# Building the score stacks of an attention block by transfers within SBUF, 16 rows each

**Trace summary.** The page is one execution under the profiler, slowest core; times in us unless marked ns, Lnnn a source line. Parts: engine busy times, 40 slices in busy tenths (PEclk is TensorE's granted clock), DMA queues, the critical chain, the costliest instruction groups (busy, mean ns, idle before and its releaser), DMA issues. The chain is left out here.

```text
span 2130.2 us, 40526 instructions
## 1 busy us (share of the span) xinstructions
PE 1736.4 (82%) x11404; PEld 1083.6 (51%) x11404; DVE 1344.9 (63%) x2818; ACT 1043.4 (49%) x1877; POOL 872.0 (41%) x1104
## 2 busy tenths in 40 slices
PE   2678888988989889988999888512999899999940
PEld 1333344444444444444444444312888788888840
DVE  5566978887888887888888777541333233333328
ACT  1145556566566655656656556421444344444425
POOL 3001111233333423423423313463666566666648
PEclk9578889899999998989989889555999999999975
DMA  5445644545456455455554453432588676667648
GB/s 161 128 116 161 182 136 117 153 117 144 121 130 160 103 135 149 112 132 144 124 141 115 107 129 117 139 109 41 101 162 163 108 103 105 100 99 103 105 84 272
DMA packets 247661, 273.13 MB, mean 128 GB/s; under 512 B 121905, under 2 KB 185393, under 8 KB 247409
## 3 DMA queue, kind: packets, MB, share of 16 engines
q1 hardware_dynamic: 177024, 154.81, 31.0%
q0 software_dynamic: 45040, 87.33, 19.2%
q10 hardware_dynamic: 25472, 29.36, 4.3%
HBM read 138.91 MB, written 113.87 MB: 119 GB/s over the span
## 5 line engine op out<-in xcount | busy, mean ns | idle before, releaser
L811 ACT ACTIVATE probs<-stp 128x512 f32<-128x512 f32 x1024 | 573.2, 598 | 525.9 <-PE stp L709 520.0
L1031 DVE TENSOR_REDUCE a_mx<-sm 128x1 f32<-128x512 f32 x1024 | 680.9, 683 | 224.4 <-PE sm L701 221.4
L701 PE MATMUL sm<-k_st,q_st 48*128 48x512 f32 x1024 | 476.4, 519 | 115.0 <-DVE a_mx L1031 74.8
L709 PE MATMUL stp<-q_st,k_st 50*128 50x512 f32 x1024 | 464.5, 519 | 28.4 <-DMA q_st<-mt_d 26.0
L701 PEld LDWEIGHTS sm<-k_st,q_st 48*128 48x128 f32 x1024 | 190.3, 206 | 484.9 <-DVE a_mx L1031 298.2
L679 PE MATMUL cacc<-probs,v_aug 128*32 128x512 f32 x2048 | 311.4, 684 | 1.3 <-ACT probs L811 1.2
L1362 DVE SCALAR_TENSOR_TENSOR e_h<-ps_u,u_scale,e_sg 128x512 f32<-128x512 f32 x142 | 106.6, 751 | 309.8 <-PE ps_u L1282 308.0
L1252 POOL DMA_INDIRECT sum_d<-e_yw,e_pair x142 | 226.6, 1596 | 178.7 <-ACT e_yw L1336 143.4
L709 PEld LDWEIGHTS stp<-q_st,k_st 50*128 50x128 f32 x1024 | 184.7, 204 | 48.3 <-issue 20.0
L1280 PE MATMUL ps_g<-e_x_t,we_hi 128*128 128x256 f16 x568 | 156.3, 275 | 57.6 <-DMA e_x_t<-e_xg 57.3
L1325 ACT ACTIVATE e_sg<-ps_g,g_scale 128x512 f32<-128x512 f32 x142 | 97.5, 687 | 196.1 <-PE ps_g L1282 189.8
(11 more groups left out here) (199 smaller groups left out, 3004.0 us busy)
## 6 DMA issues: line engine op xcount, KB each, us to landing
qk_d<-qk_hi SPq DMA_DIRECT2D x256, 128.0 KB, 2.4
q_st<-qk_d SPq DMA_DIRECT2D x128, 192.0 KB, 3.4
k_st<-qk_d SPq DMA_DIRECT2D x128, 192.0 KB, 4.4
qk_d<-qk_lo SPq DMA_DIRECT2D x128, 128.0 KB, 3.8
y_d<-a_y POOLq DMA_DIRECT2D x16, 512.0 KB, 4.5
a_xp<-in_L_attn_hidden_states POOLq DMA_DIRECT2D x16, 512.0 KB, 7.8
a_yp<-y_d POOLq DMA_DIRECT2D x16, 512.0 KB, 8.8
sum_d<-zeros SPq DMA_DIRECT2D x16, 512.0 KB, 3.9
```

Of the source, the lines that this page charges most:

```text
L701: te.matmul(sm[r % 2][:], q_st[at:at + KR, ga, slot, t * P:(t + 1) * P], k_st[at:at + KR, ga, slot, :], start=True, stop=True).then_inc(sm ...
L709: te.matmul(stp[r % 2][:], k_st[at:at + KM, g, r // 2, j * P:(j + 1) * P], q_st[at:at + KM, g, r // 2, :], start=True, stop=True).then_inc ...
L811: sc.activation(probs[:, j % 2, r, :], stp[r % 2][:], ACT.Exp, scale=HD ** -0.5).then_inc(exp_done, 1)
L1031: ve.reduce_max(mx[:, ga % 2, row:row + 1], sm[r % 2][:], AX_X).then_inc(max_done[r % 2], 1)
```

**Old kernel.**

| what | value |
|---|---|
| median of 3 runs | 2123.08 us |
| profiled execution | 2131.73 us, its span 2130.2 us |
| busy share PE, DVE, ACT, POOL | 82%, 63%, 49%, 41% |
| 40,526 instructions, DMA packets | 247,661, 273.13 MB |
| queue q1 | 177,024 packets, 154.81 MB, 31.0% of 16 engines |
| qk_d<-qk_hi, 128 KB x256 | 2.4 us to landing |
| qk_d<-qk_lo, 128 KB x128 | 3.8 us to landing |
| q_st<-qk_d, 192 KB x128 | 3.4 us to landing |
| k_st<-qk_d, 192 KB x128 | 4.4 us to landing |

**Task.**

```python
def _attn_block(x, ln_gamma, ln_beta, W_qkv, b_qkv, W_out, b_out):
    B, S, _ = x.shape                       # 16, 512, 256
    xn = layernorm(x) * ln_gamma + ln_beta
    qkv = jnp.einsum('bsh,oh->bso', xn, W_qkv) + b_qkv
    q, k, v = qkv.reshape(B, S, 3, 16, 16).transpose(2, 0, 3, 1, 4)
    scores = jnp.einsum('bhqd,bhkd->bhqk', q, k) / 4.0
    probs = jax.nn.softmax(scores, axis=-1)
    ctx = jnp.einsum('bhqk,bhkd->bhqd', probs, v)
    out = jnp.einsum('bsh,oh->bso', ctx.transpose(0, 2, 1, 3).reshape(B, S, 256), W_out) + b_out
    return x + out

x = x + layernorm(_attn_block(layernorm(x), ...))
x = x + layernorm(mixture_of_8_experts_top_2(layernorm(x)))
```

**Patch.** The writes of q and k to DRAM and the tensor `qk_d` go. A stack is filled by 24 transfers in each group, 96 in a batch: for each of q and k, each half, each slot and each of the three parts, 16 rows of 2 KB straight from `qk_hi` or `qk_lo`, every fourth partition of the half. ScalarE, ahead of writing `qk_hi` anew, waits for the two stacks of the pair instead of the writes to DRAM.

```diff
-STACK = 4 * 16
-WRITES = 12 * 16
+STACK = 24 * 16
...
-                def write_qk(i, c, k):
-
-                    wait(sp, free["qk"], 4 * i + 2 * c + k + 1)
-                    carry(sp, sp_passed)
-                    if k == 0:
-                        wait(sp, stack_in[2 * c], STACK * i)
-                        wait(sp, stack_in[2 * c + 1], STACK * i)
-                    for r, src in enumerate((qk_hi, qk_lo, qk_hi) if k else (qk_hi, qk_hi, qk_lo)):
+                def stack(i, g, old):
+
+                    c = g // 2
+                    for k, (st_, parts) in enumerate(((q_st, (qk_hi, qk_hi, qk_lo)), (k_st, (qk_hi, qk_lo, qk_hi)))):
+                        wait(sp, free["qk"], 4 * i + 2 * c + k + 1)
+                        carry(sp, sp_passed)
+                        wait(sp, st_full, old)
                         for a in range(2):
-                            sp.dma_start(qk_d[k, c, a, r], src[a * HALF:(a + 1) * HALF, 2 * c + k, :].bitcast(F32)).then_inc(qk_w[c], 16)
-
-                def stack(i, g, old):
-
-                    c = g // 2
-                    wait(sp, qk_w[c], WRITES * (i + 1))
-                    carry(sp, sp_passed)
-                    wait(sp, st_full, old)
-                    for k, st_ in enumerate((q_st, k_st)):
-                        for a in range(2):
-                            src = qk_d[k, c, a].rearrange("r (d s) n -> (r d) (s n)", s=4)[:, g % 2 * 1024:(g % 2 + 1) * 1024]
-                            sp.dma_start(st_[a * HALF:a * HALF + KR, g, :, :].rearrange("p s n -> p (s n)").bitcast(F32), src).then_inc(stack_in[g], 16)
+                            for slot in range(SLOTS):
+                                head = a * HALF + SLOTS * (g % 2) + slot
+                                for r, src in enumerate(parts):
+                                    at = a * HALF + r * HD
+                                    sp.dma_start(st_[at:at + HD, g, slot, :].bitcast(F32),
+                                                 src[head:(a + 1) * HALF:4, 2 * c + k, :].bitcast(F32)).then_inc(stack_in[g], 16)
...
-                        write_qk(b + 1, 0, 0)
-                        write_qk(b + 1, 0, 1)
                         stack(b + 1, 0, 16 * (n + 1))
...
-                        write_qk(b + 1, 1, 0)
-                        write_qk(b + 1, 1, 1)
                         stack(b + 1, 2, 16 * (n + 3))
...
                     elif kind == "qk":
-                        wait(act, qk_w[i // 2], WRITES * d)
+                        for g in (i // 2 * 2, i // 2 * 2 + 1):
+                            wait(act, stack_in[g], STACK * d)
```

More of the change, by code:

```diff
@@ L272, with attention @@
 BANK = {(kind, i): n % NB for n, (_, kind, i, _) in enumerate(USES)}
-def attention(nc, W, R, x, y_d, x2_d, xn2_d, table_d, sum_d, qk_d, mt_d, wm_d, router, w_src, w_max, cleared):
+def attention(nc, W, R, x, y_d, x2_d, xn2_d, table_d, sum_d, mt_d, wm_d, router, w_src, w_max, cleared):
     B = x.shape[0]
@@ L348, in attention @@
         centred, routed, route_exp, ranked = sem("centred"), sem("routed"), sem("route_exp"), sem("ranked")
-        qk_w = [sem(f"qk_w{c}") for c in range(2)]
         stack_in = [sem(f"stack_in{g}") for g in range(G)]
@@ L1504, in build @@
     sum_d = dram("sum_d", [T + DUMP, H])
-    qk_d, mt_d = dram("qk_d", [2, 2, 2, KR // HD, HALF, S]), dram("mt_d", [2, HG * S])
+    mt_d = dram("mt_d", [2, HG * S])
     table_d = dram("table_d", [E * RT, 4], I32)
@@ L1529, in build @@
                 R[part] = weights.enter_context(nc.sbuf_tensor(f"we_{part}", [P, E * WE], F16, side="right"))
-            attention(nc, W, R, x, y_d, x2_d, xn2_d, table_d, sum_d, qk_d, mt_d, wm_d, router, w_src, w_max, (cleared, 16 * clears(T)))
+            attention(nc, W, R, x, y_d, x2_d, xn2_d, table_d, sum_d, mt_d, wm_d, router, w_src, w_max, (cleared, 16 * clears(T)))
         with ExitStack() as ctx:
```

**Predicted.** It took attention to be bound by TensorE, VectorE and ScalarE waiting for one another, SyncE's queue mattering only if a stack lands late. Group 3's 12 us loss less group 0's 24 us gain made -12 us: 2111 us, between 2075 and 2160 us.

**After the run.** Change in run time: +6.7%.

The kernel after takes 2260.59 us (2252.08 to 2263.34, 4 runs) against 2121.09 us before (2112.35 to 2123.99, 4 runs): ratio 1.0665, 95% interval 1.0619 to 1.0712, 139.5 us slower. The forecast was 2111 us, faster. The traffic did what the change meant it to: the page after shows 222.89 MB moved where 273.13 MB were, and 68 GB/s of HBM traffic over the span where 119 GB/s were. The time went the other way.

What follows compares the result with a forecast made beforehand.

Steps and rivals of the forecast that it cites:

- 0.3 us to issue a transfer of 16 rows: SyncE's queue, filling stacks: estimated issue time of one transfer, so 7.3 us for a group's 24 where 1.7 us did.
- bad case: Group 3: 16 rows cost 0.42 us to issue, stack 3.5 us late per batch, 56 us, 2155 us; slower had 0.30.
- the 24 us of gain it counted: Group 0: stack finished about 6 us sooner, ending the score product's wait for group 2's maxima; 1.5 us a batch.
- The 3 us a batch: Score product's wait behind group 0's stack: 21.3 + 10.4 us for maxima rows and 8.0 us for k in 13 batches.
- 2.4 us to land: Group 3's last transfer: landing time taken from the writes of qk_hi; issued at about 672.8, it lands at 675.2.
- 0.8 us late as forecast: Group 3: stack lands at 675.2 against its first product at 674.5, each batch; some 12 us over 16 batches.

**Why the prediction was wrong.**

**The cause.** A stack is the set of rows of q and k from which TensorE takes its score products (`sm` and `stp`) for four heads; SyncE's queue fills it. Each of the new transfers, 16 rows out of SBUF, costs that queue 0.63 us. The change makes 24 of them for a stack, so the stack of group 3 (stack 3), which is issued behind the row maxima of group 1, takes 15.4 us to issue in place of 1.7 us and lands after TensorE needs it, at the fifth of a batch's 16 steps (step 4). TensorE takes its instructions in order and stands still for about 10.7 us in a batch (10.5 to 10.9 us in the four read one by one). Over the program it waits 191.3 us for stacks, against 34.7 us before. Issued ahead of those maxima and otherwise unchanged, the same 96 transfers a batch gave 2119.90 us, 0.9988 of the time before (0.9969 to 1.0007), in place of 2260.59 us.

**The step that failed: 0.3 us to issue a transfer of 16 rows.** The prediction drew a line between a two-row transfer at 0.25 us and one of 48 rows at 0.42 us, both of which read DRAM. Measured were 0.589 us, 0.633 us with the gap: twice the estimate, and more than the 0.42 us that the prediction took as its bad case. Between 16 and 48 rows the number of rows does not set the price: from SBUF to SBUF 16 rows took 0.589 us and 48 rows 0.591 us; from DRAM 16 rows took 0.420 us and 48 rows of k 0.422 us. A price nearer to the right one stood in the trace of the kernel before. Its writes of `qk_hi` and `qk_lo` out of SBUF, 64 rows each, took 0.596 and 0.598 us to issue (issues by line, 300 to 1200 us: ns min/median/max of one):

```profile
L418 SPq DMA_DIRECT2D qk_d<-qk_hi x184: 445/596/1546, 329.3 to 1182.8; - x184
L418 SPq DMA_DIRECT2D qk_d<-qk_lo x92: 596/598/1435, 332.4 to 1181.5; - x92
```

The prediction read their time to landing (2.4 us) and not their time to issue. With 0.633 us its own sum gives 665.5 + 15.2 + 2.4 = 683.1 us against a product due at 674.5 us: 8.6 us late, 138 us over 16 batches, less the 24 us of gain it counted, 2237 us. Without that gain the sum is 2261 us, and 2260.59 us were measured; that they meet so closely is in part luck, as the landing took longer than the 2.4 us in it.

**The gain of 24 us that did not come.** The prediction held that the stack of group 0 would be finished some 6 us sooner, so that the maxima of group 2, queued behind it, would come sooner too. By the timelines of SyncE's queue it takes about as long as before. From the first transfer for that stack to the write of these maxima it is 15.6 us in the kernel before, where the copy to DRAM, the wait and the read lie between, and 15.2 us in the kernel after, where 24 transfers do (other batches gave 15.9 and 16.2 us before, 16.2 us after):

```profile
673.20 2.38 SPq L418 DMA_DIRECT2D qk_d<-qk_hi  x4
...
688.82 0.32 SPq L435 DMA_DIRECT2D mt_d<-a_mt  x1
```

```profile
733.77 1.12 SPq L419 DMA_DIRECT2D q_st<-qk_hi  x2
...
748.96 0.52 SPq L426 DMA_DIRECT2D mt_d<-a_mt  x1
```

With stack 3 issued first, which takes the other loss away, the time is 2119.90 us against 2122.18 us before, and TensorE waits 31.9 us for the maxima rows against 26.0 us: with 24 transfers a stack there is next to no gain. The 3 us a batch from which the 24 us were taken were also too many, as the sum added the waits of TensorE's products and of its weight loads, which in part are one and the same pause (timelines of the kernel before, one such pause). The products alone waited 21.3 us for maxima rows and 5.8 us for k in the 13 batches, 2.1 us each.

```profile
231.27 0.19 PEld L709 LDWEIGHTS stp<-q_st,k_st 50*128 50x128 f32 x2 [1.94 <-DMA q_st<-mt_d]
231.27 0.50 PE L709 MATMUL stp<-q_st,k_st 50*128 50x512 f32 x2 [1.62 <-DMA q_st<-mt_d]
```

**A term too small in the same sum: 2.4 us to land.** The median is 1.9 us, but the last transfer of stack 3 came in 5.0 us after its issue, in a stretch where three 512 KB transfers of GpSimd's were under way and the DMA engines were 93% busy. Together, as an estimate: 0.8 us late as forecast, 8 us more of issuing and 2.6 us more of landing are 11.4 us; the trace shows 10.7 us. The trace before had the sign of it. The last transfer of stack 3, issued at about 666.7 us, took 6.7 us to land, at about 673.4 us and not at 671.5 us as the prediction had it. The stack came 1 us ahead of its first product at 674.5 us, and not 3 us. The Trainium skill, page "DMA: Bandwidth & Descriptors", section "Anatomy of one DMA", puts the fixed part of a transfer that GpSimd issues at about 2.0 us. For these transfers, which SyncE issues, the median of 1.9 us comes near it, and the 5.0 us shows how far one transfer on the critical path can be from it under load.

**What held.** That the end hung on where stack 3 lands against step 4 was right, and so was the other side in kind: dropping the write, the wait and the read through DRAM does help, once the transfers are few. With 8 transfers of 48 rows a stack (other rows than the stack should hold) the kernel took 2071.36 us, 51 us less than the 2122.18 us before, and no wait for the maxima rows was left. The same rows moved by 24 transfers took 2267.71 us. Between the profiled executions of the kernel before and the one with 8 transfers, TensorE's waits for k and for the maxima rows fell by 43 us and its busy time by 28 us, at a mean granted clock of 0.885 against 0.869. What the lower traffic alone gave was not measured apart: from 300 to 1200 us the DMA engines were 51% busy before and 26% after, and the kernel after is the slower one.

**What was not the cause.** Not the transport within SBUF and not the stride of four partitions: the kernels with the same rows by 8 and by 24 transfers differ only in how the bytes are split, and lie 196 us apart, and the old copy in DRAM read back by 24 transfers a stack took 2385.75 us. Not the queue's total load: it is 96 x 0.633 = 61 us of a batch, in the kernel that issues stack 3 first as in the slow one, and only the place of those 61 us differs. Not ScalarE's new wait for the stacks ahead of writing `qk_hi` anew: the kernel that issues stack 3 first has it too. The Trainium skill, page "Perfetto Trace Analysis", section "What 'DMA-bound' means", names the issuing engine's sequencer, its track solid with DMA slices, as one of the things a kernel can be bound on. By that rule the trace agrees for the 15.4 us of stack 3, in which the track is solid; but the average would mislead, as the queue has idle stretches elsewhere in the batch and the loss comes from one deadline.

**TensorE's clock.** After the wait of 10.70 us the products ran at half rate (windows of the kernel after: us, busy time and number for each engine, clock, DMA share, GB/s):

```profile
715.00:725.00 10.00, 8.59 (x54) 4.14 (x50) 7.92 (x20) 7.35 (x14) 5.65 (x6) 1.00 0.30 70
725.00:737.90 12.90, 2.20 (x13) 1.55 (x11) 3.07 (x5) 0.94 (x2) 3.08 (x4) 0.71 0.61 186
737.90:748.00 10.10, 10.10 (x40) 3.81 (x41) 6.58 (x15) 5.99 (x12) 1.54 (x1) 0.52 0.16 52
748.00:760.00 12.00, 11.65 (x78) 6.10 (x75) 10.89 (x31) 6.65 (x13) 1.05 (x2) 1.00 0.08 25
```

The granted clock was 1.00 (2.4 GHz) before the wait and 0.52, about 1.2 GHz, in the 10 us behind it; in the 12.9 us between, TensorE was busy for 2.20 us. The Trainium skill, page "TensorE: Matmul & The Clock Gate", section "What's actually happening", says that the half rate is the state at rest and activity releases it; these rows agree. No cost of it beyond the wait shows: a batch grew by 8.6 us and the wait is 10.7 us, and TensorE's busy time over the attention part is 1125.9 us against 1132.2 us before, which has stretches at a lower clock of its own.

**What to carry to other kernels.**

Price a split of transfers by the number of issues before you look at bytes or rows, and take the price from a transfer of the same kind in the trace: here 0.63 us each for 16 rows out of SBUF. Then multiply it by the transfers that stand between the event that lets a stack start and the instruction that needs it, and put the stack with the nearest deadline first in the queue: that alone moved this kernel from 2260.6 to 2119.9 us with no transfer saved. Take the time to landing from that place in the program, not from the median of all. Do not add the waits of two engines, or of matmuls and weight loads, that stand for one pause.

**What was not expected of the hardware.**

The time to issue hardly follows the rows in this range: 0.589, 0.591 and 0.596 us for 16, 48 and 64 rows out of SBUF, 0.420 and 0.422 us for 16 and 48 rows out of DRAM. The source goes with the difference of 0.17 us, but it is not the whole of it. In the kernel before, the read of q out of DRAM, also 48 rows, took 0.365 us by the median, the two-row read 0.248 us, and the write of the maxima, which comes out of SBUF, 0.316 us (0.520 us in the kernel after). What makes these differences was not tried. A transfer of 32 KB that lands in 1.9 us by the median took 5.0 us beside three of 512 KB.
